# A two-layer metaformer kernel: eight consecutive tokens a partition in the first pass, permuted tokens in attention

## What was changed

In the first pass, partition p of an x tile now holds the eight consecutive tokens 8p to 8p+7 of the tile's 1,024 in place of tokens p, 128+p, and so on. So each partition's load is one run of 4 KB in place of eight runs of 512 B. After the transposes the tokens of a row stand in the order (j, q) for token 8q + j; ScalarE writes zT in runs of 32 tokens, and rows in `zt_scratch` and the columns of the bias keep that permuted order. Attention works on the permuted rows. Its x load, its t1 store (both 128 KB a row) and its load of the bias put each token at its place by going in strips of 32 partitions, four transfers in place of each one; the W x write on ScalarE undoes the permutation, so what the recurrence reads is as before.

```diff
@@ -104,6 +104,9 @@
 FX = 16
 FOLD_AT = ((0, EXPERTS * P), (EXPERTS * P, EXPERTS * P + 2 * COLS), (EXPERTS * P + 2 * COLS, EXPERTS * P + 3 * COLS),
            (EXPERTS * P + 3 * COLS, EXPERTS * P + 3 * COLS + EXPERTS))
+
+
+JP = 4
 
 
 def norm_pass(nc, io, zt_d, bias_d, fold_d):
@@ -150,7 +153,7 @@
         f_in, fold, fold_v, parked = sem("f_in"), sem("fold"), sem("fold_v"), sem("parked")
         zt_out = [sem(f"zt_out0_{u}") for u in range(2)]
         b_out = [sem(f"b_out0_{u}") for u in range(2)]
-        x_v = io["x"].rearrange("(m j p) c -> m p j c", j=QT, p=P)
+        x_v = io["x"].rearrange("(m p j) c -> m p j c", j=QT, p=P)
         zt_v = zt_d.rearrange("p (m t) -> m p t", t=QR * COLS)
         b_v = bias_d.rearrange("(m r) h k -> m (r h) k", r=QR)
         N0 = ROWS // QR
@@ -297,8 +300,10 @@
                     upto(act, zt_out[a], m - 1 - a, 8)
                     upto(act, b_mm, m - 2)
                     for i in range(2):
-                        last = act.activation(zt[a][:, i * 512:(i + 1) * 512], psT[a][:, i, :], ACT.Identity,
-                                              bias=ln_cols[:, 1:2], scale=ln_cols[:, 0:1])
+                        last = act.activation(
+                            zt[a][:].rearrange("p (r j q) -> p j r q", r=QR, j=QT)[:, 4 * i:4 * i + 4],
+                            psT[a][:, i, :].rearrange("p (j r q) -> p j r q", j=4, r=QR), ACT.Identity,
+                            bias=ln_cols[:, 1:2], scale=ln_cols[:, 0:1])
                     last.then_inc(zt_s, 1)
                 if inside(m - 2, N0):
                     upto(act, b_mm, m - 1)
@@ -462,14 +467,19 @@
         t1_out = [sem(f"t1_out{u}") for u in range(2)]
         wx_out, warm_in, c_in = sem("wx_out"), sem("warm_in"), sem("c_in_a")
 
-        x_v = io["x"].rearrange("(r j p) c -> r p j c", j=NT, p=P)
+        x_v = io["x"].rearrange("(r q t j) c -> r j q t c", t=NT, j=JP, q=P // JP)
         z_v = zt_d.rearrange("p (r t) -> r p t", t=COLS)
-        t1_v = t1_d.rearrange("(r j p) c -> r p j c", j=NT, p=P)
+        t1_v = t1_d.rearrange("(r q t j) c -> r j q t c", t=NT, j=JP, q=P // JP)
         FIRST, LAST, U = -3, ROWS + 4, 4
         PER_ROW = COLS // SEG
+        bias_v = bias_d.rearrange("(q t j) h k -> t j q (h k)", t=NT, j=JP)
         WARM_LOAD = ROWS - 6
         EARLY = (WARM_LOAD - 2) // RG
         MOST = ROWS - 2
+
+        def strip(j):
+
+            return slice(j * (P // JP), (j + 1) * (P // JP))
 
         def wx_row(u):
 
@@ -495,7 +505,7 @@
             for dst, src in loads:
                 sp.dma_start(dst, src).then_inc(w_in, 16)
             later = [(wo_s[:], io["Wo"]), (wt_s[:], io["WT"]), (ident[:], io["ident"])]
-            later += [(bias[:, t], bias_d[t * P:(t + 1) * P]) for t in range(NT)]
+            later += [(bias[strip(j), t].rearrange("p h k -> p (h k)"), bias_v[t, j]) for t in range(NT) for j in range(JP)]
 
             def body(k, u):
                 if inside(k + 4):
@@ -503,14 +513,16 @@
                     sp.dma_start(zT[u % 4][:], z_v[k + 4]).then_inc(z_in[u % 4], 16)
                 if inside(k + 1):
                     need(sp, t1_s, k - 2)
-                    sp.dma_start(x_t[(u + 1) % 4][:], x_v[k + 1]).then_inc(x_in[(u + 1) % 4], 16)
+                    for j in range(JP):
+                        sp.dma_start(x_t[(u + 1) % 4][strip(j)], x_v[k + 1, j]).then_inc(x_in[(u + 1) % 4], 16)
                 if inside(k - 3) and (u - 3) % RG == RG - 1:
                     need(sp, wx_s, k - 2)
                     settle(sp, passed_sp)
                     sp.dma_start(wx_rows(k - 3), wx[:].rearrange("p (k s) l -> p k (s l)", s=BLK)).then_inc(wx_out, 16)
                 if inside(k - 1):
                     need(sp, t1_s, k)
-                    sp.dma_start(t1_v[k - 1], t1[(u - 1) % 2][:]).then_inc(t1_out[(u - 1) % 2], 16)
+                    for j in range(JP):
+                        sp.dma_start(t1_v[k - 1, j], t1[(u - 1) % 2][strip(j)]).then_inc(t1_out[(u - 1) % 2], 16)
                 if isinstance(k, int) and k == FIRST:
                     for dst, src in later:
                         sp.dma_start(dst, src).then_inc(rest_in, 16)
@@ -525,7 +537,7 @@
             for k in range(FIRST - 1, LAST):
                 body(k, k % U)
             for u in range(2):
-                sp.wait_ge(t1_out[u], 16 * ROWS // 2)
+                sp.wait_ge(t1_out[u], 16 * JP * ROWS // 2)
             sp.wait_ge(wx_out, 16 * NRG)
             for q in range(WARM // BLK):
                 load_warm(sp, q, EARLY, NRG)
@@ -593,7 +605,7 @@
             dve.tensor_copy(w_h[:], w_s[:]).then_inc(w_split, 1)
             dve.wait_ge(w_split, 1)
             dve.tensor_tensor(w_l[:], w_s[:], w_h[:].bitcast(F32), ALU.subtract).then_inc(w_split, 1)
-            dve.wait_ge(rest_in, 5 * 16)
+            dve.wait_ge(rest_in, (3 + NT * JP) * 16)
             dve.tensor_scalar(wo_half[:], wo_s[:], 0.5, None, ALU.mult).then_inc(w_split, 1)
             dve.tensor_copy(wt_h[:], wt_s[:]).then_inc(w_split, 1)
             dve.wait_ge(w_split, 4)
@@ -642,9 +654,9 @@
                     dve.bn_stats(wx_stat[:, bass.ds(k - 4, 1), :], wx_row((u - 4) % U)).then_inc(wstat_s, 1)
                 if inside(k - 1):
                     need(dve, out_mm, k)
-                    dve.wait_ge(x_in[(u - 1) % 4], (k - 1 - (u - 1) % 4) * 4 + 16)
+                    dve.wait_ge(x_in[(u - 1) % 4], ((k - 1 - (u - 1) % 4) * 4 + 16) * JP)
                     need(dve, yh_s, k - 2)
-                    need(dve, t1_out[a], k - 1 - a, 8)
+                    need(dve, t1_out[a], k - 1 - a, 8 * JP)
                     dve.tensor_tensor(t1[a][:], psO[:, 0:COLS].rearrange("p (j c) -> p j c", j=NT),
                                       x_t[(u - 1) % 4][:], ALU.add).then_inc(t1_s, 1)
                     need(dve, t1_s, k)
@@ -708,7 +720,7 @@
                     need(act, wstat_s, k - 6)
                     if (u - 3) % RG == 0:
                         need(act, wx_out, k - 3, 16 // RG)
-                    act.activation(wx_row((u - 3) % U), psA[:, COLS:2 * COLS].rearrange("p (l s) -> p s l", s=SEG),
+                    act.activation(wx_row((u - 3) % U).rearrange("p (s j) l -> p s j l", j=2 * JP), psA[:, COLS:2 * COLS].rearrange("p (j l s) -> p s j l", j=2 * JP, l=PER_ROW),
                                    ACT.Identity).then_inc(wx_s, 1)
                 if inside(k - 1):
                     need(act, rt_mm, k)
@@ -751,7 +763,7 @@
 
             def body(k, u):
                 if isinstance(k, int) and k == 0:
-                    pe.wait_ge(rest_in, 5 * 16)
+                    pe.wait_ge(rest_in, (3 + NT * JP) * 16)
                     pe.wait_ge(w_split, 5)
                 a, b = (u + 1) % 2, u % 2
```

## The computation

```python
z = _ln_c(x); zn = layernorm(z) * ln_scale + ln_bias
q, k, v = zn @ Wq, zn @ Wk, zn @ Wv            # per row of 256 tokens, 4 heads of 32
bias = zn @ Wb                                 # [256, 256, 4]
g = sigmoid(zn @ Wg)
scores = einsum('bijhd,bikhd->bijkh', q, k) / sqrt(32) + bias[:, None]
a = softmax(scores, over k)
x = x + ((g * einsum('bijkh,bikhd->bijhd', a, v)) @ Wo)
t = tokens(x); Wx = layernorm(t) @ W.T         # then mean and variance over all tokens,
# and a scan y = sigmoid(Wx_t + y @ V.T) over segments of the tokens; layer 1 follows
```

## Baseline

| | before |
|---|---|
| time, median of 3 | 3732.84 us (3732.46 to 3735.8) |
| the profiled execution's own time | 3737.21 us |
| its span | 3735.3 us |
| PE / DVE / ACT / POOL busy | 94% / 91% / 86% / 81% |
| chain that ended last | DVE 17%, PE 15%, ACT 3%, issue 1% |
| mean granted TensorE clock | 0.971 |

### One profiled run, no edit

The page is one execution under the profiler, slowest core; times in us unless marked ns, Lnnn a source line. Parts: engine busy times, 40 slices in busy tenths (PEclk is TensorE's granted clock), DMA queues, the critical chain, the costliest instruction groups (busy, mean ns, idle before and its releaser), DMA issues. The chain is left out here.

```text
span 3735.3 us, 102554 instructions
## 1 busy us (share of the span) xinstructions
PE 3517.7 (94%) x29084; PEld 2833.3 (76%) x29084; DVE 3415.5 (91%) x14326; ACT 3215.6 (86%) x10376; POOL 3028.7 (81%) x3979
## 2 busy tenths in 40 slices
PE   7879999999999999999998798499999999999997
PEld 3458888888888888888886576388888888888886
DVE  8969999999999999999997897499999999999997
ACT  7969999999999999999997654388888888888886
POOL 6759889988988998998997100399999999999996
PEclk9989999999999999999999899699999999999999
DMA  9952222222222222222224599311111111111111
GB/s 294 317 187 75 77 77 78 76 77 79 75 77 80 75 77 80 74 78 80 74 78 147 209 410 418 121 43 52 55 49 55 49 55 51 55 53 51 55 43 32
DMA packets 385482, 390.90 MB, mean 105 GB/s; under 512 B 22832, under 2 KB 322224, under 8 KB 380592
## 3 DMA queue, kind: packets, MB, share of 16 engines
q1 hardware_dynamic: 384944, 384.58, 32.9%
HBM read 214.75 MB, written 169.74 MB: 103 GB/s over the span
## 5 line engine op out<-in xcount | busy, mean ns | idle before, releaser
L701 ACT ACTIVATE prob<-score,least 128x256 f32<-128x256 f32 x2048 | 1018.6, 505 | 0.1
L612 DVE CUSTOM_DVE_ANT_0 score<-psS,bias 128x256 f32<-128x256 f32 x2048 | 745.3, 420 | 74.9 <-PE psS L844 74.6
L1523 ACT ACTIVATE scaled<-psE,gate 128x128 f32<-128x128 f32 x2048 | 572.5, 376 | 121.0 <-PE psE L77 120.2
L771 PE MATMUL psT<-ident,prob 128*128 128x128 f32 x4096 | 574.6, 273 | 0.0
L608 DVE COPY probT<-psT 128x512 f32<-128x512 f32 x768 | 517.9, 675 | 2.7 <-PE psT L771 2.7
L75 PE MATMUL psE<-ewh,xh_m 128*128 128x512 f32 x1024 | 454.8, 444 | 35.0 <-DVE acc L1420 28.0
L771 PEld LDWEIGHTS psT<-ident,prob 128*128 128x128 f32 x4096 | 470.7, 141 | 1.8 <-issue 0.5
L1420 DVE SCALAR_TENSOR_TENSOR acc<-psE,gate,acc 128x128 f32<-128x128 f32 x1536 | 417.9, 341 | 0.0
L76 PE MATMUL psE<-ewl,xh_m 128*128 128x512 f32 x1024 | 416.5, 407 | 0.0
L77 PE MATMUL psE<-ewh,xl_m 128*128 128x512 f32 x1024 | 414.7, 405 | 0.0
L701 ACT ACTIVATION_READ_ACCUMULATOR prob<-score,least 128x1 f32 x2048 | 402.8, 197 | 0.0
(11 more groups left out here) (202 smaller groups left out, 10980.3 us busy)
## 6 DMA issues: line engine op xcount, KB each, us to landing
x<-in_x SPq DMA_DIRECT2D x64, 512.0 KB, 4.8
zt_scratch<-zt SPq DMA_DIRECT2D x64, 512.0 KB, 4.5
zT<-zt_scratch SPq DMA_DIRECT2D x256, 128.0 KB, 2.8
x_t<-in_x SPq DMA_DIRECT2D x256, 128.0 KB, 2.7
t_scratch<-t SPq DMA_DIRECT2D x256, 128.0 KB, 1.8
wx_scratch<-wx SPq DMA_DIRECT2D x64, 512.0 KB, 3.5
t1b<-t_scratch SPq DMA_DIRECT2D x64, 512.0 KB, 10.2
wxb<-wx_scratch SPq DMA_DIRECT2D x32, 1024.0 KB, 14.3
```

Source lines behind the costliest of these rows:

```text
L612: last = dve.tensor_tensor_reduce(out=score[a][:, t, n, :], in0=psS[n][:, t * COLS:(t + 1) * COLS], in1=bias[:, t, n, :], scale=1.0, scala ...
L701: last = act.activation(prob[v][:, t, n, :], score[v][:, t, n, :], ACT.Exp, bias=least[v][:, t, n:n + 1], scale=-1.0, accum_out=total[v][: ...
L771: last = pe.transpose(psT[n % 2][:, j * COLS + t * P:j * COLS + (t + 1) * P], prob[b][:, t, n, j * P:(j + 1) * P], ident[:])
L1523: last = act.activation(scaled[t // WID][:, t % WID, e, :], psE[i][:, 1, e * P:(e + 1) * P], ACT.Identity, scale=gate[u % 2][:, t, 4 + e:5 ...
```

## Measured

Run time went up by 1.5%.

The changed kernel takes 3788.03 us, the kernel before beside it 3733.48 us: a ratio of 1.0147, 95% interval 1.0134 to 1.0159. It is about 55 us slower. In the later timings of the kernel before (19 executions) and of the kernel with the wx store moved (10), one execution each ran at a lower granted clock, 0.65 and 0.83; the ratios leave these two out, the medians hold them.

The account below looks back on a forecast made before the run. It took DVE and ACT work to limit the first pass, with DMA nearly full, and PE to be busy throughout attention. About 6 to 7 us saved, less 1 us for bias strips, gave net about minus 5.5 us: 3727 us, range 3717 to 3738.

Parts of the forecast that it names:

- what SP's queue was asked: Attention, SP's issues: six more transfers add about 2.5 us a row against 5.0 us of idle, so the strips fit.
- whether x and t1 had slack: Attention: the x load comes rows ahead, and the two t1 buffers leave a row for landing.
- the price of an issue: Attention, SP: each of six more transfers a row takes 0.37 to 0.45 us to issue.
- The first pass: First pass: waits for loads shrink, about 6 to 7 us saved; 180 us cannot go below about 175.3 us.
- 1 us at the opening: First pass, opening: 1 us saved of its 4.9 us, as the first load ends later waits still.
- The DMA share: First pass: DMA share falls from 0.96 to about 0.82, estimated from stage 2100 to 2200.
- The rival named in the prediction: Attention, ACT: added pattern dimension costs 65 ns on each of 256 wx writes, 17 us, about 3744 us; chance of slower 0.15.

## Looking back

### Why the prediction was wrong

The prediction said 3727 us, in a range of 3717 to 3738 us; the change took 3788.03 us against 3733.48 us.

**The main cause.** SP issues attention's transfers in order. The change puts eight strips where two transfers stood, and once in four rows the store of the finished wx block is issued behind them. It then lands after ScalarE is back to overwrite that block. ScalarE waits, TensorE behind it: 53.4 us in 62 blocks, of the 56.7 us by which attention grew. With only the wx store moved ahead of the x strips, and every strip kept, the kernel took 3736.19 us against 3734.23 us (ratio 1.0005, 0.9995 to 1.0015). With no strip at all, but the wx store put behind the t1 store of its turn in the kernel before, it took 3934.13 us in one execution.

**The bound, from the traces.** In the turns from 300 to 2000 us that have a wx store (55 to 61 of each kernel), ScalarE wants the next block of wx 9.2 to 9.4 us after SP's t1 store starts, and the wx store lands a median 3.5 to 3.7 us after its issue. So it has to be issued within about 5.6 us of t1:

| kernel | wx store issued after t1 | ScalarE's wait |
|---|---|---|
| before | 2.7 to 3.3 us | none |
| wx store ahead of the x strips | 3.2 to 4.4 us | none |
| x in one piece, t1 in strips | 3.7 to 4.8 us | none |
| changed | 5.8 to 7.0 us | 0.86 us a block |
| before, with the store put late | 7.5 to 7.8 us, after t1 of the turn before | 2.3 us a block |

**First step that failed: what SP's queue was asked.** The prediction asked whether all issues fit into a row (2.5 us more against 5.0 us of idle) and whether x and t1 had slack. It put the delay of the wx store at nothing, without a reason: it did not follow this transfer, which stands behind eight strips and whose buffer, a single one, ScalarE writes again a row later. A queue with idle time left can still be late for one member. The trace of the kernel before had what was needed: the store issued at 1007.21 us, its median landing 3.5 us later, and the next write of wx:

```profile
1013.75 0.39 ACT L711 ACTIVATE wx<-psA 128x256 f32<-128x256 f32 x1
```

That left 3.0 us of slack.

**Second step: the price of an issue.** The prediction took 0.37 to 0.45 us for a strip, the time of a whole transfer of 128 KB. A strip of 32 KB took a median 0.60 us, and the unchanged zT load rose from 0.467 to 0.584 us; four strips took 2.5 us, often 3.1 to 3.5 us. By the price assumed, four t1 strips, zT and four x strips end about 4.2 us after t1, within the bound, so even a prediction that followed wx would have called it safe; by the measured one it is 5.8 to 7.0 us. SP came to wait for t1 only 0.86 us a row (59.3 us in 69 rows), where the prediction left it about 2.5 us. The Trainium skill, "DMA: Bandwidth & Descriptors", section "Issuing engines are not separate DMA queues", calls a sequencer's time to initiate a DMA usually small relative to the DMA itself. This trace does not bear that out for strips: 0.60 us of issue beside 2.2 us to landing, and it is the issue time that decided.

**The first pass: right in kind, too large.** Forecast were 6 to 7 us less, from the 4.7 us that VectorE waits for x between 20 and 200 us, taken as gone and scaled to all tiles, and 1 us at the opening. Of the 4.7 us, 2.0 us stayed. The pass ended 3.2 us earlier in the changed kernel (235.3 against 238.5 us) and 1.7 us earlier with attention's transfers in one piece. VectorE's waits for x over the pass fell from 9.6 to 6.2 us only, 4.2 us of that at the opening (4.9 us before), and its work stayed at 210 us. The DMA share fell to 0.92, not to the estimated 0.82 (the rows it was taken from give 0.81), at 323 in place of 319 GB/s. Larger runs could give back only waits, and these were few. That the work of VectorE and ScalarE set the pace, as the prediction said, fits this; no run tested it.

**The rest of the gain was given back in attention.** With the wx store ahead of the x strips, the first wx write came 2.7 us earlier (281.8 against 284.5 us) and the last 0.4 us later (2085.0 against 2084.6 us). Near the end of attention the recurrence's first blocks are loaded, and a zT load behind them makes GpSimd wait once. This wait, kernel before first, then with the wx store moved, then with everything in one piece:

```profile
POOL zh L552 <- DMA zT<-zt_scratch: 17.4, 1, 17.4
...
POOL zh L564 <- DMA zT<-zt_scratch: 20.6, 1, 20.6
...
POOL zh L562 <- DMA zT<-zt_scratch: 17.2, 1, 17.2
```

With strips it is 3.2 us longer, about the 3.1 us by which that attention stage grew. With only x in one piece it was 19.9 us, 2.5 us longer, and attention grew by 2.8 us. No run separates it, so this is read from the traces, not shown by an experiment.

**The rival named in the prediction** was a cost of the added dimension in ScalarE's access patterns. The changed kernel does not show it: a wx write took 384 ns against 385 ns, and a zT write 762 against 761 ns.

### What to carry to other kernels

When a transfer is split, don't only add up the issuing engine's time: go through everything issued behind the pieces, and compare for each its issue time plus landing with the moment at which its buffer is written again. A store from a single buffer that the next turn overwrites belongs ahead of loads that are needed rows later; here that one move was worth 52 us, and it made the change as fast as the kernel before, not faster. Price a piece by a piece, not by the whole transfer: the issue of a quarter cost more than that of the whole.

### What the runs showed of the hardware

The issue of a transfer did not get cheaper with its size. A t1 store of 128 KB over 128 partitions took 0.366 us of SP, a strip of 32 KB over 32 partitions 0.596 us, and in attention never under 0.549 us. With t1 alone in strips, the zT load of unchanged shape still took 0.584 us, and 0.467 us with no strips, while the x load in one piece took 0.433 us. What raises it was not settled.

In one kernel a wait of TensorE cost more than its length. In the kernel before with the wx store put late, the granted clock read 0.51 for 3.42 us behind an idle stretch of 1.89 us, and attention's matmuls, as many as before, were busy 1839.7 us against 1776.8 us. In the changed kernel, whose waits for the store averaged 0.86 us, the granted clock stayed at 1.00 from 800 to 1300 us.
